# The head of a recommendation kernel: stores in six batches, another order of the first loads, fewer and larger transfers

### What does this kernel compute?

```python
e = stack([tbl_f[ids[:, f]] for f in range(39)], axis=1)      # (1024, 39, 16), fp32
xk = x0 = e                                                   # D = 16
for idx, (W, b) in enumerate([(w0, b0), (w1, b1), (w2, b2)]): # W: (39, 39 or 64, 128)
    z = relu(einsum('bhd,bkd,hks->bsd', x0, xk, W) + b[None, :, None])
    if idx != 2:
        xk = z[:, :64, :]; direct.append(z[:, 64:, :])
    else:
        direct.append(z)
logit = sum(concatenate(direct, axis=1), axis=-1)             # (1024, 256)
h = concatenate([logit, dense_ctx], axis=1)
h = maximum(h @ W_top1 + b_top1, 0.0)                         # 272 -> 512
h = maximum(h @ W_top2 + b_top2, 0.0)                         # 512 -> 256
y = h @ W_top3                                                # 256 -> 1
```

### What was edited?

The stores of the first 128 batch rows go in six batches rather than five. ScalarE first waits for the biases and does a one-column copy, then issues parts 0 to 3 of the pair tiles (14 tiles) for steps 0 and 1, each as its rows are stored. Parts 5 and 4 (6 tiles) are issued by SyncE: step 0's behind step 0's shifted rows and tail, ahead of the copies, and step 1's behind the shifted rows and tail of step 2. For all steps but step 1 the repeated rows of both parts come in one transfer, and the two operands of the tail in one transfer; the buffers are laid side by side for it.

```diff
-FIRST_PIECES = (((0, 14, 0), (0, 14, F)), ((14, DIRECT + 1, 0), (14, DIRECT, F)), ((20, 28, 0),), ((28, 36, 0),), ((36, F, 0),))
-FIRST_BATCHES = (14, DIRECT + 1, 28, 36, F)
-FIRST_PARTS = (((0, 1), ()), ((2,), (0, 1)), ((3,), ()), ((5,), ()), ((4,), ()))
-LATER_PARTS = (2, 3, 4, 5)
+FIRST_PIECES = (((0, 6, 0), (0, 6, F)), ((6, 14, 0), (6, 14, F)), ((14, DIRECT + 1, 0), (14, DIRECT, F)),
+                ((20, 28, 0),), ((28, 36, 0),), ((36, F, 0),))
+FIRST_BATCHES = (6, 14, DIRECT + 1, 28, 36, F)
+FIRST_PARTS = (0, 1, 2, 3)
+LATER_PARTS = (5, 4)
...
     def shifts_landed(s):
-        k = len(U0) * (2 * (SLOTS + 1) if s == 0 else SLOTS + 2)
-        return s_shift[min(s, 2)], k * 16 * max(1, s - 1)
+        tiles = len(U0) * (SLOTS + 1 if s == 0 else 1)
+        repeated = len(U0) * (SLOTS + 1) if s == 1 else SLOTS + len(U0)
+        return s_shift[min(s, 2)], (tiles + repeated) * 16 * max(1, s - 1)
...
-                    for j in range(SLOTS):
-                        load_fields(repeated_of(s, part)[j * F:(j + 1) * F, :], 3 * j, s, landed)
+                    if s == 1:
+                        for j in range(SLOTS):
+                            load_fields(repeated_of(s, part)[j * F:(j + 1) * F, :], 3 * j, s, landed)
+                    elif part == 0:
+
+                        for j in range(SLOTS):
+                            rows = slice(j * F, (j + 1) * F)
+                            sp.dma_start(x_rep[rows, :, :], bass.AP(x0_dram.tensor, 3 * j * PITCH + s * N,
+                                                                    [[PITCH, F], [0, len(U0)], [1, N]])).then_inc(landed, 16)
                     load_fields(repeated_of(s, part)[ROWS0:S, :], EXTRA[part], s, landed)
...
+                rows = tail if s != 1 else directs[:, 1:3, :]
                 for p0 in range(0, TAIL, QUAD):
-                    load_fields(tail_of(s)[0][p0:p0 + QUAD, :], TAIL_A, s, tail_landed(s)[0])
-                    load_fields(tail_of(s)[1][p0:p0 + QUAD, :], TAIL_B, s, tail_landed(s)[0])
+                    sp.dma_start(rows[p0:p0 + QUAD, :, :],
+                                 bass.AP(x0_dram.tensor, TAIL_A * PITCH + s * N,
+                                         [[PITCH, QUAD], [(TAIL_B - TAIL_A) * PITCH, 2], [1, N]])).then_inc(tail_landed(s)[0], 16)
...
             load_shifts(0)
             load_tail(0)
+            for part in LATER_PARTS:
+                load_part(sp, 0, part)
             copy(0)
             sp.wait_ge(s_wp, 1)
             sp.wait_ge(s_cp, copied(0))
...
             load_tail(1)
             load_shifts(2)
             load_tail(2)
+            for part in LATER_PARTS:
+                load_part(sp, 1, part)
...
-            for k, (first, second) in enumerate(FIRST_PARTS):
+            act.wait_ge(s_bias, 96)
+
+            nc.scalar.copy(warm[:, :], bias[:, 0:1])
+            for k, part in enumerate(FIRST_PARTS):
                 act.wait_ge(s_st0[k], 16 * len(FIRST_PIECES[k]))
-                for i, parts in enumerate((first, second)):
-                    for part in parts:
-                        load_part(act, i, part)
-
-            act.wait_ge(*shifts_landed(0))
-            act.wait_ge(*tail_landed(0))
-            for part in LATER_PARTS:
-                load_part(act, 1, part)
-            act.wait_ge(s_bias, 96)
+                for i in range(2):
+                    load_part(act, i, part)
             tail_high(0)
```

More of the change, by code:

```diff
@@ L115, in build @@
     x_shift = sb("x_shift", [S, TILES0, N])
-    tail_a = sb("tail_a", [S, N])
     tail_ptr = nc.sbuf_base
-    tail_b = sb("tail_b", [S, N])
-    tail_parts = nc.alloc_sbuf_tensor_at("tail_parts", [S, N], FP32R, offset=tail_ptr)
+    tail = sb("tail", [S, 2, N])
+    tail_parts = nc.alloc_sbuf_tensor_at("tail_parts", [S, 2, N], FP32R, offset=tail_ptr)
     pair_ptr = nc.sbuf_base
@@ L122, in build @@
     direct_ptr = nc.sbuf_base
-    direct01 = sb("direct01", [S, 2, N])
-    first_parts = nc.alloc_sbuf_tensor_at("first_parts", [S, 2, N], FP32R, offset=direct_ptr)
-    direct2 = sb("direct2", [S, N])
+    directs = sb("directs", [S, 3, N])
+    direct01, direct2 = directs[:, 0:2, :], directs[:, 2, :]
+    first_parts = nc.alloc_sbuf_tensor_at("first_parts", [S, 3, N], FP32R, offset=direct_ptr)
     logits = sb("logits", [S, 2 * B // N, N])
@@ L139, in build @@
     bias = sb("bias", [S, 3])
+    warm = sb("warm", [S, 1])
     bias_t1 = sb("bias_t1", [128, J1 // 128])
@@ L258, in tail_of @@
     def tail_of(s):
-        return (tail_a, tail_b, tail_parts) if s != 1 else (direct2, direct01[:, 1, :], first_parts[:, 1, :])
+        rows, parts = (tail, tail_parts) if s != 1 else (directs[:, 1:3, :], first_parts[:, 1:3, :])
+        return rows[:, 0, :], rows[:, 1, :], parts[:, 1, :]
     def shifts_landed(s):
-        k = len(U0) * (2 * (SLOTS + 1) if s == 0 else SLOTS + 2)
-        return s_shift[min(s, 2)], k * 16 * max(1, s - 1)
+        tiles = len(U0) * (SLOTS + 1 if s == 0 else 1)
+        repeated = len(U0) * (SLOTS + 1) if s == 1 else SLOTS + len(U0)
+        return s_shift[min(s, 2)], (tiles + repeated) * 16 * max(1, s - 1)
     def tail_landed(s):
-        return s_tail[min(s, 2)], 2 * (TAIL // QUAD) * 16 * max(1, s - 1)
+        return s_tail[min(s, 2)], (TAIL // QUAD) * 16 * max(1, s - 1)
     def made0(s, k):
@@ L467, in tail_products @@
                 pool.wait_ge(*tail_landed(s))
-                nc.gpsimd.tensor_tensor(tail_a[0:TAIL, :], tail_a[0:TAIL, :], tail_b[0:TAIL, :], ALU.mult).then_inc(s_p0[1], 1)
+                nc.gpsimd.tensor_tensor(tail[0:TAIL, 0, :], tail[0:TAIL, 0, :], tail[0:TAIL, 1, :], ALU.mult).then_inc(s_p0[1], 1)
             def tail_low(s):
                 pool.wait_ge(s_th, s + 1)
-                nc.gpsimd.tensor_tensor(tail_parts[0:QUAD, :], tail_a[0:QUAD, :], tail_parts[0:QUAD, :].bitcast(FP32),
+                nc.gpsimd.tensor_tensor(tail_parts[0:QUAD, 1, :], tail[0:QUAD, 0, :], tail_parts[0:QUAD, 1, :].bitcast(FP32),
                                         ALU.subtract).then_inc(s_tl[1], 1)
```

### What did one profiled run look like?

The page is one execution under the profiler, slowest core; times in us unless marked ns, Lnnn a source line. Parts: engine busy times, 40 slices in busy tenths (PEclk is TensorE's granted clock), DMA queues, the critical chain, the costliest instruction groups (busy, mean ns, idle before and its releaser), DMA issues.

```text
span 1277.6 us, 11788 instructions
## 1 busy us (share of the span) xinstructions
PE 1164.4 (91%) x3800; PEld 719.0 (56%) x3800; DVE 1090.4 (85%) x689; ACT 561.6 (44%) x607; POOL 881.1 (69%) x560
## 2 busy tenths in 40 slices
PE   0027999999999999999999999999999999999979
PEld 0004565666656666656666566666566665666546
DVE  2018999999999999999999999999999999999971
ACT  0003544444544444444445444444444454444434
POOL 6745887888878786878788887877785555443210
PEclk9998999999999999999999999999999999999989
DMA  7789798888889888888888998888888978986110
GB/s 150 170 202 215 168 248 227 222 231 253 214 227 254 231 245 220 218 224 248 225 224 224 254 245 234 217 235 242 209 221 229 251 210 225 243 219 154 36 44 1
DMA packets 205885, 265.38 MB, mean 208 GB/s; under 512 B 71506, under 2 KB 83858, under 8 KB 204995
## 3 DMA queue, kind: packets, MB, share of 16 engines
q1 hardware_dynamic: 146368, 176.83, 50.4%
q10 hardware_dynamic: 49472, 85.23, 28.1%
q0 software_dynamic: 9984, 2.58, 1.8%
HBM read 261.83 MB, written 9.51 MB: 212 GB/s over the span
## 4 chain that ended last, share of the span: by engine, by line
PE 83%; DVE 5%; DMA 3%; POOL 3%; issue 3%; SPq 2%; ACT 1%; DVEq 0%; ACTq 0%
PE z_ps L561 32%; PE z_ps L508 12%; PE z_ps L537 8%; PE z_ps L526 8%; PE z_ps L528 7%; PE z_ps L553 4%; PE z_ps L545 4%; PE z_ps L546 4%; POOL emb L453 3%; DVE s_low L871 2%; SPq L348 2%; DVE prod L861 1%; DMA x_rep<-x_scratch 1%; DVE prod_ps L847 1%; DMA x_scratch<-x_scratch 1%
## 5 line engine op out<-in xcount | busy, mean ns | idle before, releaser
L478 POOL TENSOR_TENSOR plow<-prod,p_high 128x1024 fp32r<-128x1024 f32 x128 | 304.6, 2386 | 228.6 <-ACT p_high L679 227.5
L561 PE MATMUL z_ps<-prod,w 128*128 128x512 f32 x1024 | 460.0, 592 | 0.0
L670 ACT CAST s_high<-prod_ps 128x1536 fp32r<-128x1536 f32 (+1 forms) x192 | 249.6, 1300 | 476.9 <-DVE prod_ps L847 383.7
L861 DVE TENSOR_TENSOR prod<-x_pair,x_dup 128x2048 f32<-128x2048 f32 x192 | 437.7, 2280 | 0.0
L453 POOL DMA_INDIRECT emb<-tbl,ids_all x312 | 302.8, 971 | 113.3 <-issue 106.7
L871 DVE TENSOR_TENSOR s_low<-prod_ps,s_high 128x1536 fp32r<-128x1536 f32 (+1 forms) x192 | 302.4, 1575 | 46.7 <-ACT s_high L670 46.7
L847 DVE TENSOR_TENSOR prod_ps<-x_pair,x_dup 128x1536 f32<-128x1536 f32 (+1 forms) x192 | 304.2, 1584 | 20.3 <-ACT x_dup L694 3.5
L561 PEld LDWEIGHTS z_ps<-prod,w 128*128 128x128 f32 x1024 | 193.7, 189 | 194.4 <-issue 184.0
L508 PE MATMUL z_ps<-x_shift,w 128*128 128x512 f32 x372 | 171.0, 597 | 89.5 <-DVE x_shift L890 87.4
L526 PE MATMUL z_ps<-s_high,w_hi 128*128 128x512 f32 x512 | 227.9, 445 | 12.1 <-ACT s_high L670 6.2
L462 POOL TENSOR_TENSOR x_shift<-x_shift,x_rep 128x1536 f32<-128x1536 f32 x58 | 202.0, 3488 | 0.4
(11 more groups left out here) (80 smaller groups left out, 598.4 us busy)
## 6 DMA issues: line engine op xcount, KB each, us to landing
x_pair<-x_scratch ACTq DMA_DIRECT2D x194, 256.0 KB, 6.1
x_shift<-x_scratch SPq DMA_DIRECT2D x60, 768.0 KB
x_pair<-x_scratch SPq DMA_DIRECT2D x90, 512.0 KB, 7.2
x_pair<-x_scratch ACTq DMA_DIRECT2D x128, 192.0 KB, 5.4
x_pair<-x_scratch SPq DMA_DIRECT2D x60, 384.0 KB, 6.1
x_rep<-x_scratch SPq DMA_DIRECT2D x186, 78.0 KB
x_pair<-x_scratch SPq DMA_DIRECT2D x30, 256.0 KB, 7.0
tail_a<-x_scratch SPq DMA_DIRECT2D x93, 64.0 KB, 13.1
```

Source lines behind the costliest of these rows:

```text
L478: nc.gpsimd.tensor_tensor(plow[:, at:at + 2, :], prod[:, at:at + 2, :], p_high[:, 2 * j:2 * j + 2, :].bitcast(FP32), ALU.subtract).then_in ...
L561: last = nc.tensor.matmul(z_ps[l][:, :], w_32[:, plain_at(l, t), :], prod[:, U_SLOT[k] + t - a, :], start=False, stop=False)
L670: nc.scalar.copy(s_high[:, g % 2, 0:b - a, :], prod_ps[:, 0:b - a, :]).then_inc(s_hs, 1)
L861: nc.vector.tensor_tensor(prod[:, at:at + b - a, :], x0_pair[:, s % 2, a:b, :], x_in(l, s)[:, :].unsqueeze(1).to_broadcast([S, b - a, N]), ...
```

### What were the times without the change?

| what | value |
|---|---|
| median of 3 runs | 1277.24 us |
| the profiled execution's own time | 1279.47 us |
| its span in the profile | 1277.6 us |
| TensorE matmuls busy | 1164.4 us (91%) |
| VectorE busy | 1090.4 us (85%) |
| GpSimd busy | 881.1 us (69%) |
| ScalarE busy | 561.6 us (44%) |
| TensorE idle in front of layer 0's matmuls | 89.5 us, 87.4 of it up to the first |
| mean moved by the transfers | 208 GB/s |

### What was expected?

The prediction took the head as the bound: step 0's rows 13 us earlier plus 3 us from ScalarE's path, about 16 us, net 15 to 16 after a short wait for step 2's rows, giving 1262 us, range 1256 to 1269.

### What happened to the run time?

The kernel now needs 0.56% less time.

The kernel after takes 1269.21 us (median of 6 runs, 1267.67 to 1271.95), the kernel before 1276.43 us (6 runs, 1274.79 to 1277.92): ratio 0.9944, 95% interval 0.9930 to 0.9958, or 7.2 us less. The forecast was 1262 us, with a range of 1256 to 1269, or 15 us less. Ratios of the experiments are also to the kernel before, run again beside each.

The account below looks back on a forecast made before the run.

Parts of the forecast that it names:

- The end follows the first product of layer 1 one for one: Head of the kernel: TensorE has no gap once under way, so an earlier full rate shortens the end equally, about 16 us.
- the time at which the shifted rows can be issued: Head, step 0: last gathered row in at 56.37 us, store in about 3 us instead of 6.63, then the rows' issue.
- the rate of these rows: Step 0's shifted, repeated and tail rows: 2.4 MB at some 210 GB/s plus two microseconds, in at about 72 us.
- one trace taken as the kernel before: Baseline of the head: rows in at 85.50 us, layer 1's first product at 100.03 us, expected at 84 us after.
- ScalarE's part: Tail cast before layer 1's first product: transfer issues and table load leave its path, gaining another 3 us.
- The second gate: Step 2's shifted rows: in at 105 to 107 us, VectorE wants them at 104, so it waits a little.
- Fewer, larger transfers: Steady state: the fewer issues lie off TensorE's path and give nothing.

### Why the direction was right and the size twice too large

**Main cause of the gain.** The 6 pair tiles (1.5 MB) of parts 5 and 4 no longer run beside step 0's shifted rows. From the first issue of these rows to VectorE's start on them the kernel before took 22.4 us (21.0 in a second trace), the kernel after 16.4. With only these 6 tiles put back beside the rows it was 22.3 us again, and the kernel took 1275.5 us, where the kernel before, run beside it, took 1276.1. Of the 7.2 us gained, 6.3 go when this alone is undone.

**The end follows the first product of layer 1 one for one: right, to about a microsecond and a half.** Over eight traces, of the two kernels and of five other ways of loading, the span is 1147.5 to 1149.0 us more than the start of the second item's first product, and that lies 28.1 to 28.7 us behind the first item's (the run with held-back gathers, which stall GpSimd, is left out). Before, the first product came at 100.03 us in the first trace and 96.91 in the second, after at 89.05 us. The forecast put it at 84.

**Step that failed: the time at which the shifted rows can be issued.** The forecast had the last gathered row in at 56.4 us as before, shortened the store behind it from 6.63 to 3 us, because the pair tiles would be gone, and had the rows issued at 59. The store took 1.65 us, but that the change did this is not shown: in a second trace of the unchanged kernel it took 1.96 us, with the 6 tiles put back 1.65, and in the first trace these tiles were issued only 4.8 us behind the store. So the cause given for this term was wrong, and that the store came out short was luck. What failed was the gather: the one issued at 54.1 us landed after 6.22 us rather than 2.40, and the rows were issued at 62.1, 3.1 us late. The forecast took the 2.40 us from its one trace (the second has 5.04) and let 14 tiles of each of two steps run ahead for nothing, 7 tiles more than before. They delay the last gathers: with these 7 (parts 2 and 3 of step 1) held back until the shifted rows of step 2 are issued, the last gather landed after 2.80 us, the rows were issued at 58.6 us, and the kernel took 1265.8 us, 3.4 less than after (2.4 us between the traced executions). The Trainium skill, DMA: Bandwidth & Descriptors, section Queues, rings and completion order, says that each DMA engine takes turns between the queues that have work for it. A gather is slower beside the tiles here, but no run shows whether by such turns or by waiting until the tiles are through.

**Step that failed: the rate of these rows.** The forecast gave 2.4 MB some 210 GB/s and two microseconds, 13 us. It was 16.4 us. Neither the number of transfers (16.4 us with six more) nor mainly the gathers beside them (15.1 us without, one trace) is the reason. With pieces of 48, 48 and 32 partitions instead of 39, 39, 39 and 11 the same number of bytes took 13.1 us, and the kernel 1266.1 us, 3.1 less than after. That kernel multiplies other rows in layer 0 of step 0 than it should, with the same work, and whether reading other rows of the scratch helped was not tried; the size of the pieces is the likely cause. The Trainium skill, same page, section Why a DMA increments its semaphore by 16 and not by 1, says that a transfer goes over the largest number of engines up to 16 that divides its slowest dimension, thus 13 of 16 for 39 partitions and all for 48 and 32. The measured ratio, 16.4 to 13.1 or 1.25, lies near the 16 to 13 or 1.23 that this would give. So does the DMA share while only these rows and gathers ran, 0.91 in single transfers of the old pieces and 1.07 with the new ones, a ratio of 0.85, where 13 of 16 would be 0.81. How many engines a piece used was not read from a trace.

**Step that failed: one trace taken as the kernel before.** The forecast subtracted from a trace whose first product came at 100.03 us. A second trace of the same kernel had it at 96.91 us, 3.1 earlier, and a span of 1272.5 us rather than 1277.6. The first was of an execution 3.0 us slower than the median, the second of one 2.1 us faster; the trace of the kernel after was 1.5 us faster than its median, so the second is the one to compare it with. Counted from there, 3.1 us of the forecast gain were the first execution's slow head. The sum closes: 15.2 us forecast, less 3.1 for the trace, less 3.1 for the late issue, less 3.4 for the rate, plus 1.4, is 7.0; measured are 7.2. The 1.4 us are the way from VectorE's start on the rows to the first product, forecast 12 us and measured 10.55.

**ScalarE's part: right by the traces, undone by no run.** The forecast gave 3 us to ScalarE's cast of the tail, which would no longer wait for ScalarE's own transfer issues and for a table load. In the kernel before, the load came right in front of the cast, and TensorE waited 3.66 us for what follows from it (3.86 in the second trace):

```profile
95.11 1.28 ACT L717 ACT_TABLE_LOAD   x1 [95.11 <-issue]
96.40 0.62 ACT L717 CAST tail_parts<-tail_a 96x512 fp32r<-96x512 f32 x1
...
97.88 0.76 PE L516 MATMUL z_ps<-tail_parts,w_tail 96*128 96x512 f32 x1 [3.66 <-DVE tail_parts L900]
```

In the kernel after the cast was done by 83.2 us and this wait is gone; the way from VectorE's start on step 0's rows to layer 1's first product went from 14.5 us (14.8 in the second trace) to 10.6. So the two gains are of like size. Against the second trace of before, the first product comes 7.9 us earlier: 4.6 from the rows' stretch and 4.3 from this way, less 1.0 because the rows are issued later. They do not simply add up: with the 6 tiles back this way was still 2.9 us shorter, but the rows were in 2.1 us later than in that trace of before, which left 0.8.

**The second gate: there, but nearly free.** Step 2's rows came at 110.9 us, later than the 105 to 107 forecast, with a wait of 1.93 us as the forecast expected in kind. The copies landed at 88.9 us, no earlier than before (88.5), because parts 5 and 4 now run ahead of them. With the copies put first they landed 5.6 us earlier and the wait vanished, but the kernel took 1269.0 us, as before that edit: VectorE then waits 2.84 us for the next item's input where it had waited 1.23. A wait in front of one instruction was worth 0.4 us, not its length: over eight traces the first 1.5 us of it cost nothing.

**Fewer, larger transfers: nothing, as forecast.** With the repeated rows and the tail in single transfers again the kernel took 1268.5 us, against 1269.2.

### What carries over to other kernels?

When loads are moved ahead to fill idle DMA time, look for the small transfers that the chain waits for in that time: the price is their landing, not the bytes. Price a transfer by rows of its own shape; here the same bytes took a quarter longer in pieces of 39 and 11 partitions than in pieces of 48 and 32. Before a few microseconds of a head are subtracted, take a second trace: two of one kernel differed by 3 to 4 us just there, and a store of 6.63 us in one, which the forecast meant to shorten, took 1.96 us in the other.

### What was unexpected of the hardware?

- 2.4 MB to 128 partitions took 16.4 us in pieces of 39 and 11 partitions and 13.1 us in pieces of 48 and 32 (at other rows of the scratch). A DMA share near 1 did not mean the same rate: in windows of the first it was 1.00 at 201 GB/s, in one of the second 1.09 at 234.
- One gather of 128 rows of 64 bytes, the last of the first 39, landed after 2.4 and 2.8 us in the two traces where the DMA share in the microsecond from 54 to 55 us was 0.22 and 0.24, and after 5.0 to 7.0 us in the seven where it was 1.03 to 1.11.
- With the gathers held back, GpSimd's two subtractions took 9.04 us beside VectorE's products of layer 0, in the kernel after 4.74 us beside those of layer 1; a product of VectorE in the same stretch, 96x512, took 2.83 us rather than 0.68. No run was made to find out why.
